# Self- and cross-attention in groups of four heads, in a two-layer decoder on one core

### What does this kernel compute?

```python
x = x + _L0_attn_ref(_layernorm(x), w_qkv, w_proj)        # causal self-attention over 1024 tokens
x = x + _L0_xattn_ref(_layernorm(x), ctx, mask, ...)      # cross-attention on 77 context rows of 192
x = x + _L0_ffn_ref(_layernorm(x), ...)                   # 8 linear experts, the best 2 weighted
x = x + _L1_attn_ref(_layernorm(x), Wi, bi, Wh, bh)       # h = tanh(x_t Wi + bi + h Wh + bh), 1024 steps
x = x + _L1_xattn_ref(_layernorm(x), ctx, ...)            # cross-attention with biases
x = x + _L1_ffn_ref(_layernorm(x), ...)                   # shared part and 16 gated experts, best 4
```

```python
scores = jnp.einsum('blhd,bmhd->bhlm', q, k) / np.sqrt(16)   # masked
att = jax.nn.softmax(scores, axis=-1)
out = jnp.einsum('bhlm,bmhd->blhd', att, v)
```

### What does the change do?

The four heads of a group go through the first pass, the maxima, their transposition, the copy and the transfer together, and there are four groups a chunk. Each group has its own load of queries and of maxima, with two semaphores used in turn; a load of queries for the next chunk waits for the scores of the same group alone, and for the one block of the projection (128 features) in which its heads lie. The maxima of a group take one transposition, with 16 columns that hold four heads of four tiles. In DRAM a feature now has three rows next to one another: for queries high, low, high; for keys high, high, low. Storing a block therefore takes two transfers (the second writes the high part again), and a fetch takes one transfer of 48 partitions in place of three of 16. The keys of a chunk are fetched by 4 transfers in place of 12. The cross attention is changed in the same way, and its loads of queries through ScalarE's queue (load_q2) go; its splitting of the keys becomes one sequence of steps. The costs and ranks that the planner is given for these operations change with them. Some semaphores elsewhere are merged. The core of the diff, mostly of the self-attention:

```diff
-PARTS = [(0, 0), (0, 1), (1, 0)]
+PART = 3
+QUERY_ROWS, KEY_ROWS = (slice(0, 3, 2), 1), (slice(0, 2), 2)
...
     def keep(self, sp, n):
-        _, _, scr, row, at = self.block(n // self.M, n % self.M)
+        _, _, scr, row, at, parts = self.block(n // self.M, n % self.M)
         sp.wait_ge(self.s["part2"], n + 1)
-        sp.dma_start(scr[:, row:row + P, at:at + CW].rearrange("a p n -> p a n"), self.pair[:, n % 2]
-                     ).then_inc(self.kept[n % 2], 16)
+        keep_parts(sp, scr[row:row + P, :, at:at + CW], self.pair[:, n % 2], parts, self.kept[n % 2])
 
     def wait_kept(self, sp, c, blocks):
 
-        for r in range(2):
-            last = max(self.M * c + m for m in blocks if (self.M * c + m) % 2 == r)
-            sp.wait_ge(self.kept[r], 16 * (last // 2 + 1))
+        for m in blocks:
+            n = self.M * c + m
+            sp.wait_ge(self.kept[n % 2], 32 * (n // 2 + 1))
+
+
+def keep_parts(sp, rows, pair, parts, sem):
+
+    both_parts, again = QUERY_ROWS if parts == "query" else KEY_ROWS
+    sp.dma_start(rows[:, both_parts, :], pair).then_inc(sem, 16)
+    sp.dma_start(rows[:, again, :], pair[:, 0, :]).then_inc(sem, 16)
+
+
+def by_head(scr):
+
+    return scr[:].rearrange("(h d) r n -> (d r) h n", d=DH)
...
-        self.items.sort(key=lambda item: item[0])
-        self.item_end = [sum(item[0] <= j for item in self.items) for j in range(2 * NH)]
+        self.group = lambda item: item[0] // TC * NG + item[1] // HG
+        self.items.sort(key=lambda item: (self.group(item), item[0]))
+        G = NG * NK
+        self.item_end = [sum(self.group(item) <= n for item in self.items) for n in range(G)]
...
-    def load_q(self, sp, c):
-        sp.wait_ge(self.w.s["filled"], 5)
-        sp.wait_ge(*self.w.zeros_in)
+    def heads_of(self, hg, p):
+
+        return slice(H // 2 * p + HG // 2 * hg, H // 2 * p + HG // 2 * hg + HG // 2)
+
+    def queries_in(self, n):
+
+        k = n // 2
+        return 32 * min(k + 1, NG // 2) + 64 * max(k + 1 - NG // 2, 0)
+
+    def load_q(self, sp, n):
+        c, hg = n // NG, n % NG
+        if n == 0:
+            sp.wait_ge(self.w.s["filled"], 5)
+        if n >= 2:
+            sp.wait_ge(self.q_in[n % 2], self.queries_in(n - 2))
         if c:
-            sp.wait_ge(self.s["s2"], self.chunk_scores[c - 1])
+            sp.wait_ge(*self.w.zeros_in)
+            sp.wait_ge(self.s["s2"], self.group_scores[n - NG])
+            for p in range(2):
+                row = 64 * p + ROWS
+                sp.dma_start(self.qs[row:row + 1, self.heads_of(hg, p), :],
+                             self.w.zero_row.unsqueeze(1).broadcast_to([1, HG // 2, CW])).then_inc(self.q_in[n % 2], 16)
+        self.proj.wait_kept(sp, c, (hg // 2,))
         for p in range(2):
-            row = 64 * p + ROWS
-            sp.dma_start(self.qs[row:row + 1, :, :], self.w.zero_row.unsqueeze(1).broadcast_to([1, H, CW])
-                         ).then_inc(self.s["q_in"], 16)
-        self.proj.wait_kept(sp, c, (0, 1))
-        for p in range(2):
-            for r, (part, _) in enumerate(PARTS):
-                row = 64 * p + DH * r
-                sp.dma_start(self.qs[row:row + DH, p::2, :],
-                             self.g.q_scr[part, :, CW * c:CW * c + CW].rearrange("(r p d) t -> p d r t", p=2, d=DH)[p]
-                             ).then_inc(self.s["q_in"], 16)
+            sp.dma_start(self.qs[64 * p:64 * p + ROWS, self.heads_of(hg, p), :],
+                         by_head(self.g.q_scr)[:, HG * hg + p:HG * hg + HG:2, CW * c:CW * c + CW]
+                         ).then_inc(self.q_in[n % 2], 16)
...
+                at = CW * c + QW * b
+                sp.dma_start(self.ks[64 * p:64 * p + ROWS, b, :, QW * c:QW * c + QW],
+                             by_head(self.g.k_scr)[:, p::2, at:at + QW]).then_inc(self.s["k_in"], 16)
...
-    def maximum(self, v, j):
-        c, part, _, _ = tile_of(j)
-        v.wait_ge(self.s["highest"], self.item_end[j])
-        if j >= TC:
-            v.wait_ge(self.s["maxT"], j // TC)
-        v.tensor_reduce(self.nm[:, column(j) // P, :], self.mx[:, column(j) // P, :, 0:1 + (c > 1)], AX.X, ALU.max,
-                        negate=True).then_inc(self.s["max"], 1)
-
-    def turn_max(self, pe, c):
-        o = self.st.take(pe, "self_max", c)
-        pe.wait_ge(self.s["max"], TC * (c + 1))
-        for k in range(TC):
-            last = pe.transpose(o[0:H, P * k:P * k + P], self.nm[:, k, :], self.g.ident[:])
-        last.then_inc(self.s["maxT"], 1)
-
-    def keep_max(self, v, c):
-        v.wait_ge(self.s["maxT"], c + 1)
-        if c:
-            v.wait_ge(self.s["m_in"], 32 * c)
-        v.tensor_copy(self.mp[:], self.st.bank("self_max", c)[0:H, :]).then_inc(self.s["mp"], 1)
-
-    def load_max(self, sp, c):
-        sp.wait_ge(self.s["mp"], c + 1)
+    def maximum(self, v, n):
+        c, hg = n // NG, n % NG
+        v.wait_ge(self.s["highest"], self.item_end[n])
+        if n >= 2:
+            v.wait_ge(self.s["maxT"], n - 1)
+        v.tensor_reduce(self.nm[:, n % 2, 0:TC * HG].rearrange("p (two a t) -> p two a t", two=2, t=TC),
+                        self.mx[:, :, HG * hg:HG * hg + HG, 0:1 + (c > 1)].rearrange("p t (a two) x -> p two a t x", two=2),
+                        AX.X, ALU.max, negate=True).then_inc(self.s["max"], 1)
+
+    def turn_max(self, pe, n):
+        o = self.st.take(pe, "self_max", n)
+        pe.wait_ge(self.s["max"], n + 1)
+        pe.transpose(o[0:TC * HG, 0:P], self.nm[:, n % 2, :], self.g.ident[:]).then_inc(self.s["maxT"], 1)
+
+    def keep_max(self, v, n):
+        v.wait_ge(self.s["maxT"], n + 1)
+        if n >= 2:
+            v.wait_ge(self.m_in[n % 2], 32 * (n // 2))
+        v.tensor_copy(self.mp[:, n % 2, :], self.st.bank("self_max", n)[0:TC * HG, 0:P]).then_inc(self.s["mp"], 1)
+
+    def load_max(self, sp, n):
+        hg = n % NG
+        sp.wait_ge(self.s["mp"], n + 1)
         for p in range(2):
             row = 64 * p + ROWS
-            sp.dma_start(self.qs[row:row + 1, p::2, :], self.mp[p::2, :]).then_inc(self.s["m_in"], 16)
+            sp.dma_start(self.qs[row:row + 1, self.heads_of(hg, p), :],
+                         self.mp[HG // 2 * TC * p:HG // 2 * TC * (p + 1), n % 2, :]).then_inc(self.m_in[n % 2], 16)
...
-        pe.wait_ge(self.s["m_in"], 32 * (c + 1))
+        pe.wait_ge(self.m_in[hg % 2], 32 * ((c * NG + hg) // 2 + 1))
...
-    def load_q2(self, act, i):
-        n = self.shared[i]
-        self.proj.wait_kept(act, n, (0, 1))
-        act.wait_ge(self.s["oned"], 2)
-        if n:
-            act.wait_ge(self.s["s2"], 2 * B * NG * n)
-        self.load_heads(act, n, 1)
+            sp.dma_start(self.qs[row:row + 1, pairs, :], w.zero_row.unsqueeze(1).broadcast_to([1, HG // 2, CW])
+                         ).then_inc(self.q_in[g % 2], 16)
+        self.proj.wait_kept(sp, n, (hg // 2,))
+        for p in range(2):
+            sp.dma_start(self.qs[64 * p:64 * p + ROWS, pairs, :],
+                         by_head(self.q_scr)[:, HG * hg + p:HG * hg + HG:2, CW * n:CW * n + CW]
+                         ).then_inc(self.q_in[g % 2], 16)
```

More of the change, by code:

```diff
@@ L419, in __init__ @@
         self.st, self.g, self.name, self.ready, self.xn, self.ring = st, st.g, name, ready, xn, xn.shape[1]
-        self.s = st.sems(name, "stats power xn turned stored")
+        self.s = st.sems(name, "stats power xn turned" + " stored" * (name != "n6"))
         n = 2 * NH
@@ L511, in start @@
             last = self.inject(pe, 0, parity, m, k, first=m == 0 and k == 0)
-        last.then_inc(self.s["started"], 1)
+        last.then_inc(self.s["injected"], 1)
     def product(self, pe, t, a, part, k, m):
@@ L553, in tanh @@
         if t == 0:
-            act.wait_ge(self.s["started"], 1)
+            act.wait_ge(self.s["injected"], 1)
             self.guard(act)
@@ L576, in store_input @@
         if h == 3:
-            act.wait_ge(self.s["started"], 1)
+            act.wait_ge(self.s["injected"], 1)
         if h >= 4:
-            act.wait_ge(self.s["injected"], h - 3)
+            act.wait_ge(self.s["injected"], h - 2)
         act.activation(self.xT[:, h % 3, :, b, :], self.norm.bank(j), ACT.Copy).then_inc(self.norm.s["stored"], 1)
@@ L767, in part1 @@
         if n >= 2:
-            act.wait_ge(self.kept[n % 2], 16 * (n // 2))
+            act.wait_ge(self.kept[n % 2], 32 * (n // 2))
         out, src = self.pair[:, n % 2, 0], self.st.bank(self.name, n)[:]
@@ L843, in __init__ @@
         self.block_end = [sum(v[0] <= u for v in self.blocks) for u in range(len(self.units))]
-        self.chunk_scores = [self.scored[self.block_end[B * NG * (c + 1) - 1] - 1] for c in range(NK)]
+        self.group_scores = [self.scored[self.block_end[B * (n + 1) - 1] - 1] for n in range(G)]
         chunk_of_tile = lambda j: rank(j // TC)
+        of_group = lambda step: lambda n: rank(n // NG) + step
         of_block = lambda n: rank(self.units[self.blocks[n][0]][0])
@@ L932, in first_pass @@
```

(102 more changed lines are left out.)

135 lines of the change are left out of this document (54 added, 81 removed).

### What does the profiler show before the change?

One profiled execution on the slowest core, in us unless ns is written; L12 is line 12 of the kernel. 1 busy time (PEld: TensorE's weight loads), 2 busy tenths in 40 slices (PEclk: granted clock), 3 DMA queues, 4 the chain that ended last, 5 costly groups with the idle time before them and its releaser, 6 DMA issues.

```text
span 1408.3 us, 48623 instructions
## 1 busy us (share of the span) xinstructions
PE 1353.7 (96%) x19876; PEld 918.5 (65%) x19876; DVE 849.8 (60%) x2678; ACT 630.1 (45%) x2842; POOL 39.4 (3%) x60
## 2 busy tenths in 40 slices
PE   4798979999999999999999999999999999999998
PEld 2455436777756777776577777766667776765654
DVE  6757774268775225979661225758555565447585
ACT  2163304833524784253248876553253435433422
POOL 2000000000000000000000000000000000000000
PEclk9899989999999999999999999989999999989999
DMA  5746100021000002110000003310000200001000
GB/s 139 122 124 128 37 1 3 3 50 16 3 2 3 3 3 34 40 34 3 2 3 3 3 3 108 81 30 2 2 2 3 55 3 3 17 3 39 2 16 15
DMA packets 45471, 40.20 MB, mean 29 GB/s; under 512 B 9723, under 2 KB 44486, under 8 KB 45254
## 3 DMA queue, kind: packets, MB, share of 16 engines
q1 hardware_dynamic: 42662, 35.53, 11.1%
q10 hardware_dynamic: 2592, 1.57, 0.9%
HBM read 25.81 MB, written 10.80 MB: 26 GB/s over the span
## 4 chain that ended last, share of the span: by engine, by line
PE 90%; DVE 5%; DMA 1%; ACT 1%; issue 1%; SPq 0%; DVEq 0%; ACTq 0%
PE b L515 23%; PE b L1654 9%; PE b L534 8%; PE b L1431 6%; PE b L1023 6%; PE b L994 5%; PE b L1722 5%; PE b L939 4%; PE b L696 3%; DVE mx L948 3%; PE b L1300 3%; PE b L1275 2%; PE b L744 2%; PE b L459 2%; PE b L651 2%; PE b L501 1%
## 5 line engine op out<-in xcount | busy, mean ns | idle before, releaser
L515 PEld LDWEIGHTS b<-hp,whp 128*128 128x128 f16 x12276 | 472.1, 96 | 255.1 <-ACT hp L560 168.6
L515 PE MATMUL b<-hp,whp 128*128 128x2 f16 x12276 | 532.5, 165 | 1.0
L566 DVE TENSOR_TENSOR hp<-hist,hp 128x4 f16<-128x4 f32 x1023 | 164.5, 161 | 405.6 <-ACT hist L561 394.9
L560 ACT ACTIVATE hp<-b 128x4 f16<-128x4 f32 x1024 | 178.0, 174 | 442.8 <-PE b L515 430.2
L948 DVE TENSOR_REDUCE mx<-b 128x1 f32<-128x512 f32 (+3 forms) x304 | 189.9, 652 | 0.5 <-PE b L939 0.3
L1008 ACT ACTIVATE vp<-b 128x512 f32<-128x512 f32 x288 | 171.7, 603 | 17.7 <-PE b L997 9.8
L561 ACT ACTIVATE hist<-b 128x4 f32<-128x4 f32 x1024 | 177.2, 173 | 0.0
L534 PE MATMUL b<-whp 128*128 128x512 f16 (+6 forms) x608 | 162.1, 342 | 0.0
L1654 PE MATMUL b<-vp,heads 128*128 128x512 f16 x576 | 160.5, 380 | 0.0
L939 PE MATMUL b<-heads 128*128 128x512 f16 (+3 forms) x384 | 113.1, 333 | 5.8 <-DVE mx L948 2.8
L1431 PE MATMUL b<-we,xT 128*128 128x512 f16 x384 | 106.0, 383 | 0.0
(11 more groups left out here) (220 smaller groups left out, 1620.7 us busy)
## 6 DMA issues: line engine op xcount, KB each, us to landing
x_qs<-qx_scr SPq DMA_DIRECT2D x42, 128.0 KB
qx_scr<-xq_pair SPq DMA_DIRECT2D x16, 256.0 KB, 2.1
heads<-q_scr SPq DMA_DIRECT2D x24, 128.0 KB, 5.0
heads<-k_scr SPq DMA_DIRECT2D x36, 64.0 KB, 2.8
x<-in_x SPq DMA_DIRECT2D x8, 256.0 KB, 6.7
q_scr<-tail SPq DMA_DIRECT2D x8, 256.0 KB, 2.3
k_scr<-tail SPq DMA_DIRECT2D x8, 256.0 KB, 2.3
x_qs<-in_L_ffn_We SPq DMA_DIRECT2D x2, 1024.0 KB, 6.2
```

What stands on the lines that cost most here:

```text
L515: return pe.matmul(self.z(t)[:, m], self.w.whp[:, a, k, m * P:(m + 1) * P], self.g.hp16[:, (t - 1) % 2, part, k, :], start=False, stop=Tru ...
L560: act.activation(self.g.hp16[:, t % 2, 0], self.z(t), ACT.Tanh, scale=1 / LIFT).then_inc(self.s["hi_ready"], 1)
```

### How long did it take before?

| | before |
|---|---|
| median of 3 runs | 1408.14 us (1406.96 to 1416.41) |
| span of the profiled execution | 1408.3 us |
| TensorE busy | 1353.7 us (96%), of it idle matmuls of line 534: 162.1 us |
| VectorE busy | 849.8 us (60%) |
| ScalarE busy | 630.1 us (45%) |
| DMA | 40.20 MB, 45471 packets, mean 29 GB/s |
| chain of waits, share by engine | PE 90%, DVE 5%, DMA 1%, ACT 1% |

### Faster or slower?

Run time went down by 2.9%.

| | before | changed |
|---|---|---|
| median | 1409.46 us (1406.96 to 1416.41) | 1369.14 us (1361.23 to 1376.77) |
| ratio | | 0.9709, 95% interval 0.966 to 0.9759 |
| span of the profiled execution | 1408.3 us | 1367.9 us |
| until the first tanh of the recurrence | 220.2 us | 203.6 us |
| first to last tanh | 1052.5 us | 1039.4 us |

The account below looks back on a forecast made before the run. The prediction took the serial recurrence of 1024 steps as a chain, with the attentions bounding the time where they stand bare ahead of and behind it. 1408 - 10 - 5 - 8 + 2 = 1387 us, range 1357 to 1409.

Parts of the forecast that it names:

- The start: Ahead of the recurrence, in chunk 0: earlier scores take 10 us off the self-attention and 5 us off the cross attention.
- the self-attention of chunk 0: Ahead of the recurrence: the first group needs a quarter of 17.6 us, scores may begin 13 us sooner; 10 us taken off.
- the cross attention: Ahead of the recurrence: the same barrier from 143.98 to 151.36 us; three quarters are 5.5 us, of which 5 taken.
- The recurrence: Steps from 740 to 1000 us: earlier groups help chunk 3, the lost head start hurts; net loss of 2 us.
- The end: Behind the recurrence: idle matmuls fill 15.9 us, the gated experts' work stays; half taken off, 8 us.
- The other side: In the recurrence: interleaved work slows another 223 steps to 1.17 us, costing 36 us, ending at 1423 us; slower chance 0.10.

### Why the forecast of 1387 us had the right direction, and where it was wrong

**The main cause.** Before, the second pass of every chunk's self-attention waited for the row maxima of all 16 heads, so that the first pass (reductions on VectorE) and the second (exponentials on ScalarE) of a chunk followed one another. Chunk 3 therefore came late to the recurrence, which stood still for 36.7 us at step 741, and chunk 0 came late to its start. With the maxima taken by groups of four heads, the passes overlap. With the wait for all the maxima put back into the changed kernel, in the self-attention and the cross attention, the time was 1399.7 us in place of 1369.1, and the recurrence waited 51.7 us at step 741: 30.6 of the 40.3 us are gone. For chunk 3 it is the self-attention's wait that counts: its last exponential there started at 849.7 us before, at 776.2 us in the changed kernel and at 859.3 us with the wait put back, and what follows up to the recurrence's input took 145, 143 and 131 us. The page "Perfetto Trace Analysis" of the Trainium skill, section "Optimization Strategy", says that where the most-contended engine changes over time, interleaving those regimes may help. The trace agrees: between 550 and 730 us ScalarE's exponentials of the self-attention took 0.00 us before and 41.39 us after, while VectorE reduced for 80.24 and 57.56 us.

The forecast was a gain of 21 us; 40.3 us came. Most of the difference lies in the recurrence.

**The start: forecast 15 us sooner, measured 16.6.** The sum came out, its terms did not, so that its agreement is luck. For the self-attention of chunk 0, 10 us were forecast; its last products with the values moved by 15.8 us. (The row at 102.26 us, which the forecast took for the last product, is the last but one group; the last came at 103.42 us.) About half of the 15.8 us is the wait for the maxima: from the first reduction to the end of the products chunk 0 took 43.5 us before, 35.5 us in the changed kernel and 44.2 us with that wait put back, where the recurrence started 7.2 us later. The other half is that the first pass itself started at 52.56 us in place of 60.25. The forecast did not see this half. Each part of the change brings some of it: the first pass started at 55.71 us with the groups and the old storage, at 56.76 us with the new storage and no groups. For the cross attention, 5 us were forecast and nothing came: from its first reduction to its last exponential in chunk 0 it took 23.8 us before and 26.4 us after. The barrier there was removed, but its 16 reductions now stretch over 14.7 us in place of 6.3. SyncE issues each group's zero rows and fetches in turn, the last of them until 126.92 us, and the transfers of the maxima of the first two groups come behind them; the four of these span 4.71 us at their issue:

```profile
125.98 0.94 SPq L1229 DMA_DIRECT2D x_qs<-qx_scr  x2
128.22 4.71 SPq L1276 DMA_DIRECT2D x_qs<-x_mp  x4
```

That these issues are what stretches the first pass is read from the trace and was not tried.

**The recurrence: forecast 2 us longer, measured 13.1 us shorter.** This is the step that failed. In the trace of the kernel before, the stretch from 740 to 1000 us, in which 223 steps were counted, was read as a pace of 1.17 us a step with chunk 3 barely ready, and what a shorter start leaves undone was set against it. It was not a pace: one step took 36.7 us and the others there about 1.0 (260 less 36.7 us, over 222 steps). A look at the starts of the tanh would have shown it. The wait ended with the input of chunk 3, 34.5 us after the last step that could do without it had begun, and the change moved that input from 994.61 to 918.84 us. Yet only 13.1 of the 36.7 us are won within the recurrence. During the wait TensorE was not idle: idle matmuls took only 5.2 us of it, and between 978 and 997 us the chain of waits of before ran through 72 matmuls of the linear experts, and before that through matmuls of the gated experts. In the changed kernel such work goes between the steps, in the place of idle matmuls (93.8 us of them within the recurrence, before 142.3), and stretches the steps: from step 512 to 640 the 128 steps took 131.8 us, before 117.2. Without the one that waited, all other steps of the recurrence took 22.0 us more than before. Some 12 us of this lie in the steps that began at TensorE's lower clock (24 steps of 1.77 us, before 21 of 1.28, against 1.00 and 0.99 us for the rest); how much of that is the clock and how much the work in those steps was not separated. So the forecast was right that work from elsewhere moves into the steps; it missed the single wait that outweighs it.

**The end: forecast 8 us shorter, measured 10.7.** The reason given was half of 15.9 us of idle matmuls behind the recurrence; these were counted to 1350 us, and to the end of the kernel there are 19.8. They fell by 4.0 us. The larger part is that fewer matmuls of the gated experts were left over behind the recurrence, 216 in place of 240, and with their second matmuls 8.4 us less work, which the forecast had taken to stay. How much is left over follows the planner's order: with one planned cost changed from 0.52 to 0.55 us and nothing else, the kernel before had 284 left over, and this part took 150.2 in place of 135.6 us. So of the 10.7 us no more can be called the maxima's own than the 6.8 us that were lost again with the wait for all the maxima put back, and these too include such a shift (228 left over). That the forecast came near here is luck in part.

**The other side.** The rival forecast, in which the new order lengthens another 223 steps to 1.17 us and the kernel ends at 1423 us, did not come about, and its price rests on the same misread mean. Its mechanism was at work, in small: the 22.0 us by which the other steps grew.

**What stays open.** The new storage is worth some 12 us on top of the groups (1369.1 us, and 1380.8 with the groups on the old storage) and costs 28 us without them (1438.6 against 1410.6). The part of this that comes from the transfers and the part that comes from the order were not separated. The loads of queries by group are worth 17 us (1386.5 us when each load waits again for all scores of the chunk before), spread over the recurrence and its end, and no single wait accounts for them.

### What carries over to other kernels?

Where two passes over the same data are limited by different engines, look for the wait that makes the second pass wait for the whole of the first, and cut it into groups; the gain can lie far from the passes, in a chain that needs their result. Before a mean over a stretch is taken for a pace, look at the single steps: one wait of 36.7 us and a slow pace have the same mean. In a kernel whose order is planned by a program, run one harmless change of the plan beside each experiment, since the order alone moved this one by 1%, from 1410.6 to 1423.9 us.

### What did the runs show of the hardware that was not expected?

The times of the four executions of the changed kernel spread by 1.1%, from 1361.23 to 1376.77 us, and go with the mean granted clock of TensorE: 0.982 at 1361.23, 0.977 at 1368.6, 0.974 at 1369.69, 0.968 at 1376.77 us. In the profiled execution the clock fell from its level of 2.4 GHz to 1.2 GHz five times during the recurrence, for 44.4 us in all; the 24 steps that began in those stretches took 1.77 us in the mean, the others 1.00. Two of the falls, in stretches: their length, then busy time of TensorE (matmuls, weight loads), VectorE, ScalarE and GpSimd, then the granted clock as a share of 2.4 GHz, the DMA share and GB/s:

```profile
796.00:799.00 3.00, 1.32 (x32) 0.96 (x24) 0.36 (x3) 1.68 (x7) 0.69 (x1) 1.00 1.06 406
...
799.00:806.00 7.00, 6.55 (x55) 5.18 (x55) 0.96 (x6) 1.60 (x8) 0.00 (x0) 0.51 0.21 83
...
870.00:884.00 14.00, 13.91 (x250) 10.98 (x248) 11.94 (x46) 4.84 (x32) 1.54 (x2) 1.00 0.02 4
...
884.00:898.00 14.00, 14.00 (x163) 9.77 (x160) 7.93 (x34) 9.21 (x32) 0.00 (x0) 0.52 0.02 4
```

Ahead of the first, TensorE was busy for 1.32 of 3 us; ahead of the second for 13.91 of 14 us, and the clock fell all the same. In these rows a busy TensorE was thus no sign that the clock would hold; what brought the falls stays open.
